# The last layer of a four-stage kernel: four steps in other places, and the bias of its down product in rounded form

## The edit

ScalarE makes `yv` in place of GpSimd. GpSimd makes the own values (`normed`) ahead of the power of the statistics. VectorE takes the input statistics ahead of the masking of the hidden rows. TensorE turns the memory rows ahead of the down product, from a tile and a load of their own. The bias of the down product, an exact product over 8 rows, becomes one rounded product over 40 rows: rows 0 to 7 hold the bias as the rounded type keeps it, rows 32 to 39 what rounding left, the rows between are zero; the choices are laid out twice, 128 wide, to match.

```diff
+        BIAS_ROWS = QUAD + E1
+        bias_parts = sb("down1_b_parts", [BIAS_ROWS, C], F32R)
+        bias_high = sb("down1_b_high", [BIAS_ROWS, C], F32R)
+        mem_rows = sb("mem_rows", [P, CH, C])
-        hot = sb("chot", [P, CH, E1])
-        hotT = sb("hotT", [E1, T])
+        hot = sb("chot", [P, CH, QUADS, QUAD])
+        hotT = sb("hotT", [BIAS_ROWS, T], F32R)
...
@@ SyncE @@
                 sp.wait_ge(mT_ps, free(s))
+                sp.dma_start(mem_rows[:, :, :], own_rows(d["ctx_1024"].rearrange(by_rows, p=P), s)).then_inc(mem_rows_in, 16)
                 sp.wait_ge(h_ps, free(s))
                 sp.dma_start(mem[:, :, :], own_rows(d["ctx_1024"].rearrange(by_rows, p=P), s)).then_inc(mem_in, 16)
...
@@ GpSimd @@
+            def clear_hot():
+                nc.gpsimd.memset(hot[:, :, :, :], 0.0)
+                nc.gpsimd.memset(bias_parts[:, :].bitcast(F32), 0.0).then_inc(hot_cleared, 1)
-            def layer_norm(s):
-                pool.wait_ge(u_done, done(s))
-                pool.wait_ge(mix_step, free(s, 5))
-                nc.gpsimd.tensor_tensor(yv[:, :, :], u[:, :, :], ratio[:, :].unsqueeze(2).to_broadcast([P, CH, C]), ALU.mult) \
-                    .then_inc(y_done, 1)
...
                 work(x, z_low)
                 work(m, u_low)
+                work(m, values)
                 work(f, in_power)
-                work(m, values)
                 work(h, z_power)
-                work(m, layer_norm)
                 work(b, gather)
-            pipeline(pool, period, product_low, None, up_low)
+            pipeline(pool, period, product_low, clear_hot, up_low)
@@ ScalarE @@
+            def layer_norm(s):
+                act.wait_ge(u_done, done(s))
+                act.wait_ge(mix_step, free(s, 5))
+                for ch in range(CH):
+                    last = nc.scalar.activation(yv[:, ch, :], u[:, ch, :], ACT.Copy, scale=ratio[:, ch:ch + 1])
+                last.then_inc(y_done, 1)
...
                 work(m, mem_turned)
+                work(m, layer_norm)
                 work(m, gate_tanh)
@@ VectorE @@
+            def bias_low():
+                dve.wait_ge(w["loaded"], w["n_loads"])
+                dve.wait_ge(hot_cleared, 1)
+                low_rows = slice(QUAD, QUAD + E1)
+                nc.vector.tensor_copy(bias_parts[0:E1, :], w["down_b"][0:E1, :])
+                nc.vector.tensor_copy(bias_high[low_rows, :], w["down_b"][low_rows, :]).then_inc(bias_cast, 1)
+                dve.wait_ge(bias_cast, 1)
+                nc.vector.tensor_tensor(bias_parts[low_rows, :], w["down_b"][low_rows, :], bias_high[low_rows, :].bitcast(F32),
+                                        ALU.subtract).then_inc(bias_split, 1)
...
-                nc.vector.tensor_tensor(hot[:, :, :], tie[:, :, :], tops, ALU.is_equal).then_inc(hot_step, 1)
+                for ch in range(CH):
+                    last = nc.vector.tensor_scalar(hot[:, ch, 0:2, 0:E1], tie[:, ch, :].unsqueeze(1).to_broadcast([P, 2, E1]),
+                                                   best[:, ch:ch + 1], None, ALU.is_equal)
+                last.then_inc(hot_step, 1)
...
-                nc.vector.tensor_copy(hotT[:, :], ps_moe[0:E1, 1, T:2 * T]).then_inc(oT_done, 1)
+                nc.vector.tensor_copy(hotT[:, :], ps_moe[0:BIAS_ROWS, 1, T:2 * T]).then_inc(oT_done, 1)
...
+                work(f, in_stats)
                 work(x, chosen)
-                work(f, in_stats)
                 work(h, mix)
...
-            pipeline(dve, period, None, up_weights, up_bias)
+            pipeline(dve, period, None, up_weights, up_bias, bias_low)
@@ TensorE @@
                 pe.wait_ge(low_made, 2)
+                pe.wait_ge(bias_split, 1)
...
             def turn_mem(s):
-                pe.wait_ge(mem_in, 16 * s + 16)
+                pe.wait_ge(mem_rows_in, 16 * s + 16)
                 pe.wait_ge(q_done, done(s))
-                transposes(ps_in[:, 0, :], lambda ch: mem[:, ch, :]).then_inc(mT_ps, 1)
+                transposes(ps_in[:, 0, :], lambda ch: mem_rows[:, ch, :]).then_inc(mT_ps, 1)
...
-                    last = nc.tensor.transpose(ps_moe[0:E1, 1, T + ch * P:T + (ch + 1) * P], hot[:, ch, :], ident)
+                    last = nc.tensor.transpose(ps_moe[:, 1, T + ch * P:T + (ch + 1) * P],
+                                               hot[:, ch, :, :].rearrange("p r e -> p (r e)"), ident)
...
-                    last = nc.tensor.matmul(to, hotT[:, ch * P:(ch + 1) * P], w["down_b"][:, :], start=False, stop=True)
+                    last = nc.tensor.matmul(to, hotT[:, ch * P:(ch + 1) * P], bias_parts[:, :], start=False, stop=True)
...
                 work(h, attention)
                 work(m, gate)
+                work(m, turn_mem)
                 work(x, down)
-                work(m, turn_mem)
```

More of the change, by code:

```diff
@@ L1646, in memory_layer @@
         biased = sem("biased")
+        hot_cleared = sem("hot_cleared")
+        bias_cast, bias_split = sem("bias_cast"), sem("bias_split")
         held = sem("held")
@@ L1650, in memory_layer @@
         mem_in = sem("mem_in")
+        mem_rows_in = sem("mem_rows_in")
         (slot_set, x2_done, in_step, in_rstd, u_done, y_done, n_done, uT_ps, mT_ps, uT_done, uT_low, nT_done, mT_done, q_ps, q_done, g_ps, g_log, a_done) = [
@@ L2144, in attention @@
                 pe.wait_ge(n_done, done(s))
+                pe.wait_ge(mem_in, 16 * s + 16)
                 for ch in range(CH):
@@ L2226, in late_weights @@
         "up": sb("up1_raw", [P, CC, E1, FH]), "up_b": sb("up1_raw_b", [P, E1 * FH // P]),
-        "down": sb("down1_w", [P, E1 * FH // P, C]), "down_b": sb("down1_b", [E1, C]),
+        "down": sb("down1_w", [P, E1 * FH // P, C]), "down_b": sb("down1_b", [QUAD + E1, C]),
         "norm_col": sb("norm_col", [P, CC]), "norm_row": sb("norm_row", [P, C]), "gate_row": sb("gate_row", [P, C]),
@@ L2241, in late_weights @@
     }
-    late["n_loads"] = 16 * (len(sources) + CC - 1)
+    late["n_loads"] = 16 * (len(sources) + CC)
     def load(eng):
@@ L2250, in load @@
             tile = late[name]
+            if name == "down_b":
+                for at in (0, QUAD):
+                    eng.dma_start(tile[at:at + E1, :], source).then_inc(late["loaded"], 16)
+                continue
             eng.dma_start(tile[tuple(slice(None) for _ in tile.shape)], source, allow_slow_non_contiguous=True).then_inc(late["loaded"], 16)
```

## The program it belongs to

```python
# L1_xattn: memory attention
normed = _rmsnorm(hidden_states, norm_w)
v_pool = jnp.concatenate([normed, memory_state], axis=1)
q = jnp.einsum('bsh,oh->bso', normed, q_w)
k = jnp.einsum('bth,oh->bto', v_pool, k_w)
logits = jnp.einsum('bsd,btd->bst', q, k) * scale          # masked: causal over own rows, all memory rows
attn = jax.nn.softmax(logits, axis=-1)
h_tilde = jnp.einsum('bst,bth->bsh', attn, v_pool)
alpha = jax.nn.sigmoid(jnp.einsum('bsh,oh->bso', hidden_states, gate_w) + gate_b)
return (1.0 - alpha) * hidden_states + alpha * h_tilde
# L1_ffn: the expert with the highest logit
top1 = jnp.argmax(xt @ Wg.T, axis=-1)
def body(y, p):                                            # for each of 8 experts, 64 hidden channels
    s_e, b_e, w1, bb1, w2, bb2, eid = p
    h = jax.nn.gelu((xhat * s_e + b_e) @ w1 + bb1, approximate=False)
    out = h @ w2 + bb2
    return (y + (top1 == eid)[:, None] * out, None)
```

## Baseline

| | |
|---|---|
| median of 3 runs | 801.08 us (798.6 to 804.91) |
| the profiled execution: time / span | 804.06 us / 801.5 us |
| memory layer, about | from 580 us of the span to the end |
| stretch 660 to 680 us: TensorE busy, granted clock | 19.23 of 20 us, 1.00 |
| same stretch: VectorE, ScalarE, GpSimd busy | 15.96, 7.57, 9.28 us |
| stretch 760 to 801 us: TensorE busy, granted clock | 32.08 of 41 us, 0.83 |

### Profiler output for the unedited kernel

The page is one execution under the profiler, slowest core; times in us unless marked ns, Lnnn a source line. Parts: engine busy times, 40 slices in busy tenths (PEclk is TensorE's granted clock), DMA queues, the critical chain, the costliest instruction groups (busy, mean ns, idle before and its releaser), DMA issues. The chain is left out here.

```text
span 801.5 us, 15051 instructions
## 1 busy us (share of the span) xinstructions
PE 670.4 (84%) x5000; PEld 521.6 (65%) x5001; DVE 500.0 (62%) x1145; ACT 316.4 (39%) x544; POOL 251.3 (31%) x275
## 2 busy tenths in 40 slices
PE   1459999999999988832979999998849899999986
PEld 1246767666675756521868888887737677777764
DVE  3567798898889757253555444446435777777551
ACT  2225856557484762430122222221113444344330
POOL 2222415334142431052462000045235344442210
PEclk9868999999999998655998999999968999999996
DMA  8393101010500000002980000085010011110000
GB/s 194 99 354 111 28 1 40 0 39 13 183 1 14 15 1 14 2 13 63 346 296 20 26 26 26 26 289 176 14 40 23 25 40 39 39 40 27 27 14 13
DMA packets 50823, 55.27 MB, mean 69 GB/s; under 512 B 19264, under 2 KB 46816, under 8 KB 48992
## 3 DMA queue, kind: packets, MB, share of 16 engines
q1 hardware_dynamic: 41184, 30.86, 12.9%
q0 software_dynamic: 7200, 23.07, 8.3%
q10 hardware_dynamic: 2400, 0.84, 0.4%
HBM read 39.30 MB, written 15.47 MB: 68 GB/s over the span
## 5 line engine op out<-in xcount | busy, mean ns | idle before, releaser
L1479 DVE TENSOR_TENSOR act_rows<-act_rows,eps 128x512 f32<-128x512 f32 x38 | 26.1, 687 | 76.3 <-PE eps L1531 56.0
L1529 PE MATMUL eps<-high_w,ehT_high 128*128 x152 | 61.0, 401 | 8.5 <-issue 5.3
L852 DVE TENSOR_REDUCE qs<-ps_att 128x4 fp32r<-128x1024 f32 (+1 forms) x48 | 57.1, 1220 | 15.0 <-PE ps_att L1107 15.0
L1530 PE MATMUL eps<-low_w,ehT_high 128*128 x152 | 60.5, 398 | 0.0
L1531 PE MATMUL eps<-high_w,ehT_low 128*128 x152 | 60.4, 397 | 0.0
L1346 POOL TENSOR_TENSOR low_w<-raw_w,high_w 128x1024 fp32r<-128x1024 f32 x18 | 43.2, 2426 | 34.6 <-DMA raw_w<-in_L_ffn_expert_wv 21.3
L450 POOL TENSOR_TENSOR qk<-rope_a,rope_b 128x512 f32<-128x512 f32 x16 | 23.0, 1439 | 88.1 <-DVE rope_b L842 88.1
L604 ACT ACTIVATE probs<-ps_att 128x1024 f32<-128x1024 f32 x48 | 47.8, 1027 | 7.1 <-PE ps_att L1129 7.0
L1449 ACT ACTIVATE act_rows<-eps 128x512 f32<-128x512 f32 x38 | 22.8, 599 | 69.2 <-PE eps L1531 69.1
L1449 ACT ACT_TABLE_LOAD x8 | 10.3, 1283 | 91.9 <-PE eps L1531 91.9
L858 DVE RECIPROCAL y_rec<-ps_att 128x256 f32<-128x256 f32 x16 | 28.1, 1757 | 28.9 <-PE ps_att L1155 28.5
(11 more groups left out here) (318 smaller groups left out, 1911.9 us busy)
## 6 DMA issues: line engine op xcount, KB each, us to landing
slots<-zeros SPq DMA_DIRECT2D x1, 8576.0 KB, 28.0
high_w<-in_L_ffn_expert_wv POOLq DMA_DIRECT2D x6, 1024.0 KB, 10.1
raw_w<-in_L_ffn_expert_wv POOLq DMA_DIRECT2D x6, 1024.0 KB, 14.5
high_w<-in_L_ffn_expert_proj POOLq DMA_DIRECT2D x3, 1024.0 KB, 6.4
raw_w<-in_L_ffn_expert_proj POOLq DMA_DIRECT2D x3, 1024.0 KB, 8.6
rows<-slots SPq DMA_DIRECT2D x19, 128.0 KB, 2.0
slots<-out_rows SPq DMA_DIRECT2D x19, 128.0 KB, 1.7
ctx_in<-in_ctx SPq DMA_DIRECT2D x8, 256.0 KB, 2.9
```

The costliest lines, as they stand in the source:

```text
L852: nc.vector.tensor_reduce(minus, ps_att[half][:, :, :].rearrange("p b (i k) -> p b i k", k=w), AX.X, ALU.max, negate=True).then_inc(s_max[ ...
L1529: nc.tensor.matmul(to, hT_high[lane][:, cc, :], high_w[:, these], start=cc == 0, stop=False)
L1530: nc.tensor.matmul(to, hT_high[lane][:, cc, :], low_w[:, these], start=False, stop=False)
```

## A guess before measuring

The prediction took TensorE's own order, about 22 us per batch element, to bound the kernel. Gains of 12 us (5.4, 5.0 and 1.6) less losses of 3.3 us (0.8 and 2.5) gave about 9 us: 792 us, range 786 to 799.

## On the chip

New time over old: 0.9943, so faster.

| | before | after |
|---|---|---|
| median of 15 runs | 800.9 us (797.51 to 805.64) | 796.72 us (794.06 to 800.46) |
| ratio to before, 95% interval | | 0.9943 (0.9923 to 0.9963) |
| profiled execution: time / span | 804.06 / 801.5 us | 796.01 / 794.1 us |
| period of the loop, choices turned to choices turned | 22.06 us | 20.28 us |

A forecast was written before the change was run, and what follows sets the result against it.

The forecast's parts named there:

- 9 us would be gained: Whole kernel: 12 us of gains less 3.3 us of losses, about 9 us, giving 792 us.
- a gain of over 1%: Whole kernel: faster by over 1%, chance 0.53; within 1% had 0.44, slower 0.03.
- losses put at 3.3 us: Wide turning of the choices, 0.8 us in all, and preparing the bias parts once, 2.5 us.
- The gains, put at 12 us: On TensorE: memory rows 5.4 us, bias products 5.0 us, last element's bias products another 1.6 us.
- preparing the bias costs 2.5 us once: After the fourth period TensorE waits for VectorE's four small operations; part was slack already, so 2.5 us.
- TensorE's own order bounds the kernel: Steady stretch: TensorE runs back to back at full clock, about 22 us per batch element, with one gap.
- moving yv removes nothing from TensorE, and that no new wait comes: Loop: yv's move saves TensorE nothing itself; z should come about 1.3 us earlier, so no new wait.
- the strongest way to the other side: z still too late for its turning, shorter period becomes an equal wait: about 804 us; slower had chance 0.03.
- Early memory rows: Ahead of the logits: the 0.77 us wait for ScalarE's copy goes, seven times, about 5.4 us.
- The bias was put at 0.42 us less per product: Bias of the down product: 0.42 us off per product, two per element, six elements, 5.0 us.
- The wide turning of the choices: Choices turned 128 wide instead of 8: perhaps 0.1 us dearer per element, 0.8 us in all.
- The end, put at 1.6 us less by its bias products: Last element, at half clock, where a bias product takes 1.2 us: another 1.6 us saved.

## Looking back

### Why the prediction was right in direction and twice too large

The measured outcome, 4.2 us or 0.6% less, has one main cause on either side. The gain: the pipeline's period fell from 22.06 to 20.28 us, 8.6 us over five periods (the fifth was 21.79 us before), and the end after them became 3.8 us shorter. The loss: TensorE stood 7.0 us, once, ahead of the fifth period, for bias parts that it needs only at that period's down product; with this wait alone moved to the down product, the kernel took 791.39 us instead of 796.72. A second loss, of 1.7 us in the traces, is the new place of GpSimd's own values.

**That 9 us would be gained.** The right direction; the time fell in the stated range of 786 to 799 us, but the gain was half of the forecast, and a gain of over 1%, held likelier than not, did not come. The terms that failed were those of the filling: losses put at 3.3 us came to 7.8 us. The gains, put at 12 us, came to 12.5 us, but by other shares: the loop's 8.6 us needed moves to which the prediction gave no saving on TensorE, and most of the end's 3.8 us came with a rise of the clock on which the prediction did not count: luck, as told below.

**That preparing the bias costs 2.5 us once.** This is the term of the sum that was mis-sized: 5.3 us by the medians, 6.1 us by the stretch of the traces around it, 5.8 us by the whole layer. VectorE's end of period was read right (u, then the preparation: three operations of 1.0 us together, where the prediction says four), but I counted it from the start of the logits of a steady period and called part of it slack. In the filling the memory rows are turned earlier and no down product follows them, so TensorE was done at 620.67 and VectorE at 627.16, 6.5 us behind. And slack is used up only if the work ahead of the real dependence may run: with the wait moved, the first logits ran at 622.20, while VectorE made z. Held back, they came behind the wait, and at a lower clock: the granted clock was 0.64 in the ten microseconds with the wait, where it is 1.00 with the wait moved, and the same four records of logits took 2.92 us instead of 1.56.

**That nothing else is lost in the filling.** It was not looked at. GpSimd's own values (`normed`), moved forward, came into the time when VectorE makes the low part of the first turned rows (`uT_low`): 2.62 us instead of 0.69, on the path to the first queries. With the wait moved and the values put back, the operation took 0.69 us, the stretch to the first logits 10.97 us instead of 12.70, and the kernel 788.84 us instead of 791.39. The Trainium skill, "SBUF — State Buffer", section "Who interferes with whom", says that a VectorE instruction with two inputs in SBUF contends with a GpSimd instruction that reads SBUF, but not with one that only writes it. By that rule the low part (two SBUF inputs) is held by the values and not by GpSimd's clearings; the two traces agree, 0.69 us beside two clearings alone and 2.62 us with the values behind them.

**That TensorE's own order bounds the kernel.** This was half of it. Before the change a second loop had nearly the same length: z's power, yv (the input rows as the mix reads them) and the gather on GpSimd, the low part of z, the up product, attention, the mix, z's statistics, and again the power. With the memory rows turned early and nothing else, the period stayed at 22.06 us and the time at 802.01 us (ratio 0.9992); with the rounded bias and nothing else it stayed at 22.05 us; with both, and yv, values and statistics in their old places, it was 22.06 us. TensorE's own part can be read from the gap ahead of the up product, 0.56 us from the turning of u before (below) and 0.39 us after: 0.17 us of the 22.06 are a wait, which leaves an estimate of 21.9 us.

```profile
674.20 0.64 PE L2052 MATMUL ps_in<-consts,u 128*128 128x128 f32 x4
674.76 0.36 PE L2087 MATMUL ps_moe<-zT_high,up_high 128*128 128x256 f32 x1
```

**That moving yv removes nothing from TensorE, and that no new wait comes.** In the loop both are so, but the weight was wrong. The prediction had z come 1.3 us earlier and gave as the strongest way to the other side that z comes too late and the shorter period turns into a wait. With early memory rows and rounded bias but without the three moves (yv to ScalarE, the values and the input statistics forward) just that happens: TensorE waits 0.85 us for z and another 0.48 us for its low part. With them the loop through GpSimd drops below TensorE's 20.28 us; with yv alone put back on GpSimd the period was 20.9 us, with the values alone put back it stayed at 20.28 us. So yv carries 0.65 us of the 1.78 us, and beside yv and the statistics the values' move was not needed; how the statistics fare alone was not run. The moves of yv and the statistics are what let the other two parts count. That the moves by themselves would bring 0.2 us per period, 22.06 to 21.9, is worked out from the rows and was not run.

**The sizes in the loop.** Early memory rows were put at 0.77 us per period, the visible gap; they brought 1.00 (1.43 to 0.43 us), as the turning itself overlaps with what follows once nothing waits behind it. The bias was put at 0.42 us less per product; it was 0.31 (0.62 to 0.31). The wide turning of the choices was put at 0.1 us dearer; it takes the same 0.22 us until the next product. 1.00 and 0.62 us from 21.9 make the measured 20.28 us. The end, put at 1.6 us less by its bias products, became 3.8 us shorter. Its bias products took 1.15 and 1.07 us before and 0.31 and 0.38 after, but the clock is in these numbers: it rose to full for the second half of the last down product (1.99 us instead of 3.78), and at full clock an exact bias product takes 0.62 us. With the memory rows alone turned early and the bias still exact, the clock rose in the same place; from the last turning of choices to the end that kernel took 9.92 us, the kernel before 12.84 and the changed one 9.31. So of these 3.5 us about 2.9 go with the clock and 0.6 with the rounded product; the two periods ahead of it gave the other 0.3 us. What made the clock rise earlier was not settled, and each kernel has one trace only.

### What to carry to other kernels

Before counting a saving on the busiest engine, follow the closed loop through all engines that repeats with the period: with two limits of nearly equal length (21.9 and 22.06 us) a change to one of them alone shows nothing (a ratio of 0.9992 here), and moves that look like by-work decide, though not all of them: the values' move was not needed in the loop and cost 1.7 us in the filling. A preparation that is made once belongs in front of its first reader, not in a general "ready" gate: the same wait cost 5.3 us at the gate, and at the reader TensorE did not wait at all. And a new order of the steps has to be read through for the filling of the pipeline as well as for the steady state, since there the engines stand to each other in another way.

### What the runs showed of the hardware

- A VectorE operation of 0.69 us took 2.62 us beside one GpSimd operation of 1.29 us, which itself was not slowed (1.26 us where VectorE was not beside it); the VectorE operation ended 0.57 us behind that operation's end. It took 2.60 to 2.62 us in all three kernels traced with the values moved forward, and 0.69 us in the five others. By the records it had started first (597.38 against 598.14); the Trainium skill, "SBUF — State Buffer", section "Who interferes with whom", has the operation that is issued first take the ports, which the records do not show here; whether GpSimd's record is late or the order is another was not settled.
- After TensorE's 7.0 us of idle time the granted clock was at its lower level of 1.2 GHz, and four records of 1.56 us took 2.92 us; after waits of 1.69 and 1.49 us in the same place it stayed at 2.4 GHz.
- A bias product over 40 rows in the rounded type took 0.31 us until the next product, one over 8 rows in exact float32, with twice the records, 0.62 us: five times the rows cost nothing that could be seen.
